# One two-bank maximum per pair of heads, two banks for the exponentials, and fillers of zeros

**Profile.** The page is one execution under the profiler, slowest core; times in us unless marked ns, Lnnn a source line. Parts: engine busy times, 40 slices in busy tenths (PEclk is TensorE's granted clock), DMA queues, the critical chain, the costliest instruction groups (busy, mean ns, idle before and its releaser), DMA issues.

```text
span 371.7 us, 6023 instructions; the slowest of 8 cores (369.3 to 371.7 us)
## 1 busy us (share of the span) xinstructions
PE 327.6 (88%) x2136; PEld 184.1 (50%) x2136; DVE 239.5 (64%) x668; ACT 204.5 (55%) x451; POOL 102.6 (28%) x119
## 2 busy tenths in 40 slices
PE   0798889989999999999999997989988878999883
PEld 0574445534434434434433343656776545777642
DVE  1933742396887887887890057988552789757334
ACT  1353032102087787787787503688884468977511
POOL 1532249171000000000000022766440266654110
PEclk9999999998999999999999999999999999999988
DMA  7995000000000000000000000000000000000000
GB/s 169 305 322 163 0 1 3 1 0 2 0 0 2 1 2 2 0 2 1 2 2 0 2 1 0 2 1 3 0 2 0 2 2 0 2 0 2 2 16 14
DMA packets 4526, 9.54 MB, mean 26 GB/s; under 512 B 1248, under 2 KB 2656, under 8 KB 4368
## 3 DMA queue, kind: packets, MB, share of 16 engines
q1 hardware_dynamic: 4064, 8.58, 7.6%
q10 hardware_dynamic: 432, 0.57, 0.6%
HBM read 8.89 MB, written 0.26 MB: 25 GB/s over the span
## 4 chain that ended last, share of the span: by engine, by line
PE 60%; DVE 15%; issue 9%; DVEq 4%; ACT 4%; POOL 4%; POOLq 2%; DMA 2%; ACTq 0%
PE ps L1375 9%; PE ps L1337 7%; PE ps L1200 5%; PE ps L1363 4%; PE ps L1325 4%; PE ps L1500 3%; PE ps L1513 3%; PE ps L1479 3%; PE ps L1285 3%; PE ps L1450 3%; PE ps L1553 2%; PE ps L1298 2%; PE ps L1527 2%; DMA x_in<-x 2%; POOLq L448 2%
## 5 line engine op out<-in xcount | busy, mean ns | idle before, releaser
L975 DVE TENSOR_REDUCE mx<-ps 128x1 fp32r<-128x512 f32 x128 | 81.0, 684 | 15.6 <-PE ps L1337 15.4
L636 ACT ACTIVATE arena<-ps 128x512 f32<-128x512 f32 x128 | 69.7, 597 | 17.1 <-PE ps L1363 15.4
L1200 PE MATMUL ps<-mats 128*128 128x512 bf16 x210 | 56.2, 389 | 0.7 <-DVE ln_ve L799 0.7
L486 POOL TENSOR_TENSOR ln_rs<-ln_ve,small 128x2 f32<-128x2 f32 (+1 forms) x10 | 8.2, 825 | 172.4 <-DVE ln_ve L799 143.6
L1375 PE MATMUL ps<-arena,v_aug 128*32 128x256 f32 x512 | 40.3, 390 | 2.9 <-ACT oT L657 2.9
L1337 PE MATMUL ps<-kk,q_max 32*128 32x512 f32 x128 | 34.6, 495 | 0.2 <-DVE mx L975 0.2
L737 ACT ACTIVATE l_p<-ps,l_nb,l_sc 128x192 f32<-128x192 f32 (+1 forms) x64 | 31.8, 508 | 5.4 <-DVE l_nb L1109 5.3
L534 POOL TENSOR_TENSOR l_p<-l_p,l_rec 128x384 f32<-128x384 f32 (+1 forms) x32 | 25.1, 785 | 33.3 <-DVE l_rec L1115 33.2
L1200 PEld LDWEIGHTS ps<-mats 128*128 128x128 bf16 x210 | 18.5, 101 | 28.1 <-issue 12.0
L517 POOL TENSOR_TENSOR rn<-ssq,small 128x8 f32<-128x8 f32 x16 | 26.1, 1640 | 20.8 <-DVE ssq L1065 20.8
L1450 PE MATMUL ps<-wqkv_sb,hT 128*128 128x512 f32 x48 | 25.0, 605 | 4.8 <-DVE wa_sb L1080 2.4
(11 more groups left out here) (233 smaller groups left out, 552.5 us busy)
## 6 DMA issues: line engine op xcount, KB each, us to landing
arena<-x SPq DMA_DIRECT2D x4, 448.0 KB, 10.4
wqkv_sb<-wqkv SPq DMA_DIRECT2D x1, 1536.0 KB, 15.7
fw_sb<-fw SPq DMA_DIRECT2D x1, 682.0 KB, 13.9
wa_sb<-ew_a SPq DMA_DIRECT2D x1, 640.0 KB, 10.3
wd_sb<-ew_d SPq DMA_DIRECT2D x1, 640.0 KB, 14.3
arena<-c_rot SPq DMA_DIRECT2D x1, 512.0 KB, 12.4
wo_sb<-wo SPq DMA_DIRECT2D x1, 512.0 KB, 15.0
fw_sb<-fw SPq DMA_DIRECT2D x1, 384.0 KB, 13.2
```

Of the source, the lines that this page charges most:

```text
L636: act.activation(prob[:, w % 3, 2 * jp + i, :], ps[:, exp_bank(m), :], ACT.Exp, scale=HD ** -0.5).then_inc(s_exp, 1)
L975: dve.tensor_reduce(mx[:, s % 2, qt, c:c + 1], ps[:, 3 + n % 3, :], AX.X, ALU.max, negate=True).then_inc(s_amax, 1)
L1200: pe.matmul(ps[:, bank, :], mats_bf[:, 0, 0:P], mats_bf[:, 0:2, :], start=True, stop=True)
```

**Timings so far.**

| what | value |
|---|---|
| time, median of 3 runs | 372.22 us (372.19 to 372.79) |
| the profiled execution, its own time | 373.51 us |
| its span on the slowest core | 371.7 us (cores: 369.3 to 371.7) |
| TensorE matmul busy | 327.6 us, 88% |
| VectorE busy | 239.5 us, 64% |
| ScalarE busy | 204.5 us, 55% |
| chain that ended last | TensorE 60%, VectorE 15%, issue 9% |
| granted clock, mean of a core | 0.987 to 0.992 |

**Reference program.**

```python
q, k, v, kp = heads(x @ W_Q.T), heads(x @ W_K.T), heads(x @ W_V.T), heads(x @ W_K_prime.T)
out_std = softmax(q @ k.T / sqrt(8)) @ v        # 16 heads of 8, over the batch
out_p   = softmax(q @ kp.T / sqrt(8)) @ v
out = (alpha * out_std + (1 - alpha) * out_p) @ W_O.T
```

**Change tried.** VectorE takes the maxima of two heads with one reduce over two neighbouring banks, which writes two columns 32 apart. The scores for the maxima get four banks (2 to 5) in two pairs, and those for the exponentials two (0 and 1) up to the last ten bodies, where they have five as before. The fillers multiply a tile of zeros, which GpSimd sets at the start, and no longer parts of the constant matrices.

```diff
--- before.py
+++ after.py
@@ -110,7 +110,7 @@
         small = sb("small", [P, 81])
         half_neg = small[:, 0:16]
         ident_r = sb("ident_r", [P, P], F32R)
-        mats_bf = mats[:, :, :].bitcast(BF16)
+        calm = sb("calm", [P, N], BF16)
         iota = small[:, 16:32]
         one_at_hd, zero = small[:, 48:80], small[:, 80:81]
         one = small[:, 17:18]
@@ -342,16 +342,20 @@
             PROJECT_IN |= {16 * g - 12: 3 * g, 16 * g - 5: 3 * g + 1, 16 * g + 2: 3 * g + 2}
 
 
-        ALL_FIVE = -(-2 * (EXPS - EXP_AFTER) // 3) * 3
+        ALL_FIVE = 2 * (EXPS - EXP_AFTER)
 
         def exp_bank(m):
-            return m % 3 if m < ALL_FIVE else (m - ALL_FIVE) % 5
+            return m % 2 if m < ALL_FIVE else (m - ALL_FIVE) % 5
+
+        def max_bank(n):
+            return 2 + n % 4
 
 
         KINDS = (1, 0, 2)
 
         def proj_bank(i):
             return i if i < 2 else 7
+
 
 
 
@@ -436,7 +440,9 @@
 
         @block.gpsimd
         def _(pool):
-            pool.memset(xn_all[:, :, D:D + 1], 1.0).then_inc(p_one, 1)
+            pool.memset(calm[:, :], 0.0)
+            pool.memset(xn_all[:, :, D:D + 1], 1.0)
+            pool.drain().then_inc(p_one, 1)
             pool.wait_ge(s_small, 16)
 
             pool.wait_ge(p_var, 1)
@@ -970,10 +976,10 @@
                 s, qt, j = n // 16, n // 4 % 4, n % 4
                 if s >= 2 and n % 16 == 0:
                     dve.wait_ge(s_mps, s - 1)
-                dve.wait_ge(s_aps, n + 1)
+                dve.wait_ge(s_aps, n + 2)
                 c = 32 * j + 24 + s % 2
-                dve.tensor_reduce(mx[:, s % 2, qt, c:c + 1], ps[:, 3 + n % 3, :], AX.X, ALU.max,
-                                  negate=True).then_inc(s_amax, 1)
+                dve.tensor_reduce(mx[:, s % 2, qt, c:c + 33:32], ps[:, max_bank(n):max_bank(n) + 2, :], AX.X,
+                                  ALU.max, negate=True).then_inc(s_amax, 2)
 
             def output(s):
 
@@ -997,7 +1003,6 @@
                 s, r = k // STEP - 1, k % STEP
                 if k < EXPS:
                     maxima(2 * k)
-                    maxima(2 * k + 1)
                 if k - 1 in PROJECT_IN:
                     parts(PROJECT_IN[k - 1])
                 if r == 7 and s >= 1:
@@ -1197,8 +1202,7 @@
 
 
                 for _ in range(times):
-                    pe.matmul(ps[:, bank, :], mats_bf[:, 0, 0:P], mats_bf[:, 0:2, :],
-                              start=True, stop=True)
+                    pe.matmul(ps[:, bank, :], calm[:, 0:P], calm[:, :], start=True, stop=True)
 
             pe.wait_ge(s_w0, FIRST_LOADED)
             pe.wait_ge(p_one, 1)
@@ -1332,9 +1336,9 @@
                 r = slice(32 * j, 32 * j + 32)
                 if n % 16 == 0:
                     pe.wait_ge(s_part, 3 * g + 2 + a)
-                if n >= 3:
+                if n >= 4 and n % 2 == 0:
                     pe.wait_ge(s_amax, n - 2)
-                pe.matmul(ps[:, 3 + n % 3, :], q_max[r, g % 2, qt * P:(qt + 1) * P], kk[r, g % 2, a, :],
+                pe.matmul(ps[:, max_bank(n), :], q_max[r, g % 2, qt * P:(qt + 1) * P], kk[r, g % 2, a, :],
                           start=True, stop=True).then_inc(s_aps, 1)
 
             def turn_maxima(s):
@@ -1355,8 +1359,8 @@
                 g, a = divmod(s, 2)
                 if m % 16 == 0:
                     pe.wait_ge(s_shift, s + 1)
-                if 3 <= m < ALL_FIVE + 3:
-                    pe.wait_ge(s_exp, m - 2)
+                if 2 <= m < ALL_FIVE + 2:
+                    pe.wait_ge(s_exp, m - 1)
                 elif m >= ALL_FIVE + 5:
                     pe.wait_ge(s_exp, m - 4)
                 r = slice(32 * j, 32 * j + 32)
```

**Predicted.** The prediction took TensorE, at 1.23 us a body, to set most of the period, with VectorE longer by at most 0.06 us. Sum: 372.2 - 2.5 (joined reduces) + 1.5 (bank waits) = 371.2 us, range 368.6 to 374.2 us.

**Outcome.** New time over old: 1.015, so slower.

The changed kernel takes 378.22 us against 372.7 us, a ratio of 1.015 (95% interval 1.0137 to 1.0164), so it is slower by 5.5 us. Eight executions of each kernel stand behind this; the 372.22 us given above was the median of the first three. The forecast was 371.2 us, in a range that ended at 374.2 us. Executions in which the cores of a die ran at a lower granted clock (405.03 us in one of the changed kernel's) are left out of all times here.

The account below looks back on a forecast made before the run.

Parts of the forecast that it names:

- TensorE sets most of the period: In the 64 attention bodies TensorE's own work fills 1.23 us; VectorE is longer by at most 0.06 us a body.
- The two reduces in one: VectorE's pair of maxima falls from 1.29 to about 1.18 us, 7 us of its time; gain bounded at 3.8 us.
- The 2.5 us of the sum: Gain taken from VectorE's joined reduces, below the 3.8 us bound because some bodies are not held by VectorE.
- The wait for one of two banks: After ScalarE's copy of the shifts, a second score waits about 0.3 us, once in some seven steps; 1.5 us added.
- The strongest way to slower: Two banks couple ScalarE and TensorE in every body: 0.1 us in 54 bodies, less 2.5 us, giving 374.8 us.
- The fillers of zeros: The zero operand has the old one's shape and type, so fillers cost the same; its memset lies under first loads.

**Why the prediction was wrong: a score waits for its bank in 22 bodies, not in seven.**

The main cause of the 5.5 us is the third bank that was taken from the exponentials. With only the banks moved, two for the exponentials and four for the maxima, and one reduce per head as before, the kernel took 378.4 to 378.7 us, where the whole change takes 378.22 us and the kernel before 372.7 us (373.1 to 373.9 us on the chip of that run). With exponentials over half the columns the changed kernel fell to 370.5 to 371.4 us, and the kernel before to 371.3 to 372.1 us.

A body is one turn of the third block's loop: two scores for maxima, two for exponentials, one weighing; a step is eight bodies. The 54 bodies with all four scores are where the exponentials went from three banks to two. From the first of them to the last TensorE took 89.32 us and now takes 95.52 us.

Point by point:

- **TensorE sets most of the period.** The prediction read 1.23 us of its own work per body, from the spacing of its matmuls, against 1.29 us for VectorE's two reduces. This held: with the reduces joined and the exponentials short, bodies without a projection or a copy still took 1.23 to 1.29 us. So shortening VectorE's work could bring little.
- **The two reduces in one.** Forecast was a fall from 1.29 to 1.18 us, 7 us of VectorE's time, of which 2.5 us would be seen. The 0.11 us behind it was assumed; no row gave it. The joined reduce takes 1.22 us, and VectorE's time for the maxima fell by 3.1 us (81.0 to 77.9 us). None of it is seen in the changed kernel: with the same two banks and one reduce per head the 53 bodies took 95.61 us, with the joined reduce 95.52 us. The 2.5 us of the sum are therefore missing from the result. The trace's two sizes, 684 ns for 512 elements and 1224 ns for 1024, give 1.055 ns an element, and two reduces back to back overlap part of their starts. The Trainium skill, Vector Engine (DVE) Microarchitecture Reference, section 5.2, gives 1.0417 ns a column and about 75 ns an instruction after overlap; by that a saving of 0.075 us a pair would be the estimate, near the 0.07 us between 1.29 and 1.22 us.
- **The wait for one of two banks: the step that failed.** The prediction laid this wait to ScalarE's copy of the shifts (the turned maxima, for the next step), which comes once a step, and put about 0.3 us once in each of some seven steps, 1.5 to 2 us in all. The size of one wait was right, and the body behind the copy does stall (1.66 us in place of 1.28 us). The number was wrong: in the 54 bodies the chip's records show 22 waits of 5.6 us in all, where the kernel before has none, and the bodies grew by 6.2 us. In a step that now takes 14.3 us, a second stalled body (1.64 us against 1.27 us) has nothing but exponentials on ScalarE around it.
- **Why it comes so often.** The copy is not what holds the bank. ScalarE begins a body's pair of exponentials 0.76 to 0.84 us after the body's first matmul, 0.77 us in the body with the copy, and ends it 1.08 us later, so the bank comes free at about 1.9 us. (Only where it first copies the weighed sums does it begin later, at 1.0 to 1.2 us.) The next body, 1.25 us behind, wants it at about 1.6 us. With three banks there was one to spare; with two every body that follows another directly is late, unless the one before was stalled itself. The figures were there in the kernel before: its pair ended 1.86 us after its body began, and the next body began after 1.23 us. The Trainium skill, TensorE: Matmul & The Clock Gate, section "Step-by-step: what each phase is for", says that the matmuls stay in program order and only weight loads are pulled ahead. This case's trace agrees: the late score's weights went in at 132.24 us, and the weighing that stands behind it started at 132.67 us and not before. A kernel with the second score placed behind the weighing wasn't tried, so how much the order in the queue adds to the lack of a bank stays open.
- **The strongest way to slower.** The prediction named two banks that couple ScalarE and TensorE in every body at 0.1 us each, and gave it 374.8 us (its own terms give 374.7 us, or 375.1 us with 54 bodies at 0.1 us). This is near to what happened: waits in 22 of the 54 bodies, 0.12 us a body on average, with nothing from VectorE to set against it. The range ended below this case's own price, though the chance for slower was put at 0.28.
- **The fourth bank of the maxima.** The prediction had no term for it. The ten bodies that hold scores for maxima alone became 0.6 us shorter, with the joined reduce or without.
- **The fillers of zeros.** The prediction put nothing down for them. Alone they took 371.69 and 373.54 us, beside 373.14 and 373.85 us, and 89.23 us for the 53 bodies beside 89.32 us: no part of the loss, and too few runs to say whether they gain something elsewhere.

**What to carry to other kernels.**

When two engines hand buffers to each other, take the time from a body's start to the moment when its reader is done with the buffer (here 1.9 us), and compare it with the moment when a later body wants that buffer again (here 1.6 us with two banks). If the first is longer, the wait comes in every body that follows another directly, and not only where the reader is interrupted. A saving on an engine that ends 0.06 us a body behind the next one is worth at most 0.06 us a body, however much busy time it takes off. And a wait found at one place should be tried on the bodies where its supposed cause is absent, before it is counted.

**What the runs showed of the hardware.**

- Shown as busy is not the same as at work: TensorE's busy time in a step rose from 12.88 to 14.22 us with the same 114 matmuls, and only the spacing of their starts (0.71 us from a body's first score to its weighing, or 1.09 us with a stall) told the wait.
- Four scores of 512 columns fit into 0.66 us of TensorE, though the record of each lasts 0.38 to 0.50 us, so the records of scores of neighbouring heads, on different rows of the array, overlap.
- One maximum over 1024 elements in two PSUM banks took 1215 to 1227 ns, two over 512 elements back to back 1.29 us: reading across the border of two banks cost nothing that the records show.
